# When a transformer layer weighs its values, and when its down weights are loaded

## The edit

The first two loads of w_down wait for the first scores and the last two for the first weighing. In the later groups a tile's weighing comes behind the V projection, and the last tile's scores and weighing come later among the down products; VectorE's order follows. The sum of squares and its root go ahead of other work at the end of a group, in the first group also ahead of the weight gain (`prepare`). The warm-up of TensorE has 12 products of 512 columns instead of 48 of 128.

```diff
@@ -241,6 +241,10 @@
                 sp.dma_start(pre["wup"][:, 4 * c:4 * c + 4],
                              w_up.rearrange("(f p) c -> p f c", p=P)[:, 4 * c:4 * c + 4]).then_inc(wup_in[c], 16)
             for c in range(CC):
+                if c == 0:
+                    sp.wait_ge(sc_done, 1)
+                if c == 2:
+                    sp.wait_ge(av_done, 1)
                 sp.dma_start(pre["wdn"][:, c], w_down[c * P:(c + 1) * P, :]).then_inc(wdn_in[c], 16)
 
             def turn_x(i):
@@ -409,11 +413,11 @@
                 for i in range(TILES):
                     for g in range(PAIRS):
                         down(s, i, g)
-                        if i == 0 and g == 1 and not (isinstance(s, int) and s == 0):
+                        if i == 0 and g == 3 and not (isinstance(s, int) and s == 0):
                             scores(s, 3)
                         if i == 0 and g == 5:
                             turn_sums(s)
-                        if i == 0 and g == 7 and not (isinstance(s, int) and s == 0):
+                        if i == 1 and g == 3 and not (isinstance(s, int) and s == 0):
                             weigh(s, 3)
 
             def group(s):
@@ -425,17 +429,18 @@
                     up(s, 4 * n)
                     project(s, n, 1, 0)
                     up(s, 4 * n + 1)
+                    project(s, n, 2, 2)
                     if n >= 1:
                         weigh(s, n - 1)
-                    project(s, n, 2, 2)
                     up(s, 4 * n + 2)
                     up(s, 4 * n + 3)
                 down_phase(s)
 
             def first_group():
                 pe.wait_ge(consts_made, 5)
-                for n in range(48):
-                    pe.matmul(flat["sc"][:, 0:P], ident[:], ident[:], start=True, stop=True)
+                for n in range(12):
+                    pe.matmul(flat["sc"].rearrange("p (a c) -> p a c", a=4), ident[:],
+                              ident[:].unsqueeze(1).broadcast_to([P, 4, P]), start=True, stop=True)
                 turn_x(0)
                 project_first(0, 0, 1)
                 project_first(0, 1, 0)
@@ -750,12 +755,11 @@
                     q_turn(s, n)
                     k_turn(s, n)
                     h_parts(s, 2 * n)
-                    if n >= 1:
-                        out_turn(s, n - 1)
                     v_first(s, n)
                     v_turn(s, n)
                     h_squares(s, 2 * n)
                     if n >= 1:
+                        out_turn(s, n - 1)
                         add_x(s, n - 1)
 
                 h_parts(s, 7)
@@ -764,25 +768,24 @@
                     ln_stats(s + 1, 0)
                     ln_stats(s + 1, 1)
                 mask(s, 3)
+                sum_squares(s)
                 if more:
                     ln_stats(s + 1, 2)
                     ln_stats(s + 1, 3)
                     ln_var(s + 2, EVERY, 4 * s + 8)
-                sum_squares(s)
+                h_gains(s)
+                final(s, 0)
                 if more:
                     ln_scale(s + 2, EVERY)
                     proj_gains(s + 1)
-                h_gains(s)
-                final(s, 0)
-                if more:
                     normalise(s + 1, 0)
                     normalise(s + 1, 1)
                 out_turn(s, 3)
-                final(s, 1)
                 add_x(s, 3)
                 if more:
                     normalise(s + 1, 2)
                     normalise(s + 1, 3)
+                final(s, 1)
                 final(s, 2)
                 final(s, 3)
 
@@ -846,15 +849,15 @@
                 for p in range(3, 8):
                     h_parts(0, p)
                     h_squares(0, p)
-                prepare()
                 for i in range(TILES):
                     ln_stats(1, i)
+                sum_squares(0)
                 ln_var(2, EVERY, 8)
-                sum_squares(0)
+                h_gains(0)
+                final(0, 0)
+                prepare()
                 ln_scale(2, EVERY)
                 proj_gains(1)
-                h_gains(0)
-                final(0, 0)
                 normalise(1, 0)
                 normalise(1, 1)
                 weight_lo(0, 1)
@@ -1086,9 +1089,9 @@
                     if n:
                         h_add(s, 2 * n)
                 h_add(s, 7)
+                h_pow(s)
                 if more:
                     ln_pow(s + 2, EVERY)
-                h_pow(s)
                 if more:
                     for i in range(TILES):
                         x_lo(s + 1, i)
@@ -1106,8 +1109,8 @@
                 all_max()
                 for p in range(1, 8):
                     h_add(0, p)
+                h_pow(0)
                 ln_pow(2, EVERY)
-                h_pow(0)
                 for i in range(TILES):
                     x_lo(1, i)
```

## The program it belongs to

```python
def _ternary_linear(x, w):
    alpha = jnp.mean(jnp.abs(w))
    w_t = jnp.sign(w) * (jnp.abs(w) > 0.5 * alpha)
    rms = jnp.sqrt(jnp.sum(x * x, -1, keepdims=True)) / jnp.sqrt(d)
    return jnp.einsum('bsd,fd->bsf', x / (rms + 1e-8), w_t)

xn = layernorm(x)
q, k, v = split(xn @ W_qkv + b_qkv)          # each (B, N, 16 heads, 32)
k = softmax(k, axis=-1)
attn = einsum('bnhd,bngd->bnhg', q * 32 ** -0.5, k)
a = einsum('bnhg,bngd->bnhd', attn, v)
h = gelu(_ternary_linear(xn, w_up))          # 512 -> 2048
out = x + a + _ternary_linear(h, w_down)     # 2048 -> 512
```

## Baseline

| | before |
|---|---|
| median of three runs | 1614.82 us |
| the profiled execution | 1617.89 us |
| its span on the core | 1615.8 us |
| TensorE busy | 1592.4 us, 99% |
| VectorE busy | 1055.5 us, 65% |
| ScalarE busy | 708.0 us, 44% |
| GpSimd busy | 346.9 us, 21% |
| granted TensorE clock | 0.998 |

### Its profile

The page is one execution under the profiler, slowest core; times in us unless marked ns, Lnnn a source line. Parts: engine busy times, 40 slices in busy tenths (PEclk is TensorE's granted clock), DMA queues, the critical chain, the costliest instruction groups (busy, mean ns, idle before and its releaser), DMA issues.

```text
span 1615.8 us, 52745 instructions
## 1 busy us (share of the span) xinstructions
PE 1592.4 (99%) x22996; PEld 793.1 (49%) x22996; DVE 1055.5 (65%) x1746; ACT 708.0 (44%) x865; POOL 346.9 (21%) x286
## 2 busy tenths in 40 slices
PE   8989999999999999999999999999999999999999
PEld 4544545545455454544545445454554545445454
DVE  7986757747476574756747577474765747667473
ACT  6264516345263452525435254352534526254351
POOL 2032221211213022131212212112130221312120
PEclk9999999999999999999999999999999999999999
DMA  8021020020200102021020200202001020210200
GB/s 332 29 53 53 29 54 28 11 46 28 55 28 22 42 21 54 28 44 38 3 54 28 54 28 2 54 28 55 28 22 41 22 54 28 42 41 3 53 2 28
DMA packets 94032, 67.33 MB, mean 42 GB/s; under 512 B 73200, under 2 KB 73200, under 8 KB 93296
## 3 DMA queue, kind: packets, MB, share of 16 engines
q1 hardware_dynamic: 93808, 63.72, 14.9%
HBM read 29.10 MB, written 16.78 MB: 28 GB/s over the span
## 4 chain that ended last, share of the span: by engine, by line
PE 96%; DVE 2%; issue 1%; DMA 1%; ACT 0%; SPq 0%; DVEq 0%; ACTq 0%
PE proj L340 29%; PE ud L395 27%; PE ud L356 27%; PE sc L368 5%; PE ov L379 5%; PE proj L326 2%; DMA region<-in_L_attn_W_qkv_dram 1%; PE ud L405 0%; DVE region L563 0%; DVE region L561 0%; DVE region L695 0%; PE tp L299 0%; DVE stats L572 0%; DVE region L554 0%; DVE wdT L555 0%
## 5 line engine op out<-in xcount | busy, mean ns | idle before, releaser
L340 PE MATMUL proj<-wq,xT 128*128 128x512 f16 x2160 | 496.1, 379 | 4.0 <-issue 3.8
L356 PE MATMUL ud<-xT,wuT 128*128 128x512 f16 x2048 | 474.8, 380 | 3.4 <-ACT wq L939 3.4
L395 PE MATMUL ud<-wdT,region 128*128 128x512 f16 x2048 | 452.6, 379 | 1.2 <-DVE hn L721 1.2
L340 PEld LDWEIGHTS proj<-wq,xT 128*128 128x128 f16 x2160 | 206.6, 98 | 253.3 <-issue 10.3
L1078 POOL TENSOR_TENSOR region<-region 128x512 f32<-128x512 f32 x105 | 150.4, 1432 | 763.6 <-DVE region L702 763.6
L356 PEld LDWEIGHTS ud<-xT,wuT 128*128 128x128 f16 x2048 | 196.6, 98 | 237.1 <-issue 4.0
L395 PEld LDWEIGHTS ud<-wdT,region 128*128 128x128 f16 x2048 | 197.8, 98 | 233.9 <-DVE hn L721 1.7
L939 ACT ACTIVATE region<-ud 128x512 f32<-128x512 f32 x240 | 143.3, 597 | 320.8 <-PE ud L356 320.2
L695 DVE SCALAR_TENSOR_TENSOR region<-region 128x1024 f16<-128x1024 f32 x120 | 147.1, 1226 | 178.5 <-ACT region L954 178.5
L633 DVE SCALAR_TENSOR_TENSOR region<-proj,ln,bias 128x512 f32<-128x512 f32 x180 | 132.9, 738 | 89.7 <-PE proj L340 89.7
L737 DVE SCALAR_TENSOR_TENSOR region<-ud,hn,region 128x512 f32<-128x512 f32 x64 | 48.1, 751 | 217.4 <-PE ud L395 216.8
(11 more groups left out here) (121 smaller groups left out, 1174.8 us busy)
## 6 DMA issues: line engine op xcount, KB each, us to landing
out_dram<-region SPq DMA_DIRECT2D x64, 256.0 KB, 2.4
x_next<-in_L_attn_x_dram SPq DMA_DIRECT2D x15, 1024.0 KB, 5.4
region<-in_L_ffn_w_up_dram SPq DMA_DIRECT2D x4, 1024.0 KB, 14.1
region<-in_L_ffn_w_down_dram SPq DMA_DIRECT2D x4, 1024.0 KB, 15.9
region<-in_L_attn_W_qkv_dram SPq DMA_DIRECT2D x3, 1024.0 KB, 9.4
x_next<-in_L_attn_x_dram SPq DMA_DIRECT2D x4, 256.0 KB, 5.8
xT<-xs SPq DMA_TRANSPOSE x60, 2.8
bias<-in_L_attn_b_qkv_dram SPq DMA_DIRECT2D x1, 768.0 KB, 7.2
```

The source lines that it names most:

```text
L340: last = pe.matmul(proj[n % 2][:], xT[:, part, c, i * P:(i + 1) * P], wq16[:, wpart, c, col * C:(col + 1) * C], start=(k == 0), stop=(k == ...
L356: last = pe.matmul(ud[f % 2][:], wuT[:, c, f * P:(f + 1) * P], xT[:, part, c, :], start=(c == 0 and part == 0), stop=(c == CC - 1 and part ...
L395: last = pe.matmul(ud[i % 2][:], hT[:, part, f, i * P:(i + 1) * P], wdT[:, f, :], start=(f == 0 and part == 0), stop=(f == FC - 1 and part ...
```

## On the chip

The kernel needs nearly the same time, 0.24% less.

| | before | after |
|---|---|---|
| median, taken together | 1615.64 us | 1612.12 us |
| ratio, 95% interval | | 0.9976 (0.9969 to 0.9983) |
| the profiled execution | 1617.89 us | 1610.14 us |
| its span | 1615.8 us | 1608.0 us |

The change makes the kernel 3.5 us faster by the medians. The two profiled executions differ by 7.8 us, but not all of that need be the change: in the trace of before TensorE was granted 0.83, 0.93 and 0.89 of its clock in 30 to 40, 90 to 100 and 100 to 110 us, after it 1.00 throughout. By an estimate from these figures that is (0.17 + 0.07 + 0.11) x 10 = 3.5 us of the 7.8. Such stretches come and go: over the 20 executions of the kernel after, the mean clock lies between 0.997 and 1.000.

A forecast was written before the change was run, and what follows sets the result against it. TensorE, busy 99% of the span, was taken to set the time. Held-back loads 2.5 us, plus earlier sum of squares 1.2, minus later weight gain 0.3, gave 3.4 us: from 1614.8 to 1611.4 us, range 1608.0 to 1614.8.

The forecast's parts named there:

- The shorter warm-up: Ahead of the first group: fewer, wider warm-up products, expected to be hidden behind the first layer norm, with no gain counted.
- The new order of the later groups: Later groups: moving the weighing and the last tile's scores reorders work nobody waited for, so about 0 gain.
- the 6.3 us put down to no engine: Later 15 groups: 3.8 us ahead of projections, 2.5 ahead of scores, read as waits for TensorE's own instructions; none counted.
- The loads of w_down: First group's scores and weighing: holding these loads back removes 2.5 us of 3.36 us of stops, read as late instructions.
- The sum of squares: End of first group: moved ahead of the weight gain and layer norm's variance, it removes TensorE's 1.21 us wait; 1.2 us gained.
- the slower side of the forecast: Sum of squares 0.3 us late in each of 16 groups, late w_down cancels its saving: about 1618 us; slower 0.09.
- The later weight gain: End of first group: gain comes some 4 us later, last low half was only about 2 us early; 0.3 us lost.

## Afterwards

### Why the forecast held, and why most of its reasons did not

The forecast was 1611.4 us, 3.4 us faster; measured were 1612.12 and 3.5. The direction and the sum were right, but of the terms only one was: that the sum came out was luck. It put the whole gain into the first group and about nothing into the later ones; by the two traces the groups behind the first bring 2.8 us, 14 times 0.20.

The main cause of the gain is the one item that was dismissed in half a sentence. **The shorter warm-up** was called hidden behind the first layer norm. Its time is hidden, but it has 72 TensorE instructions fewer (36 products, each with its weight load), and so everything behind it lies elsewhere in the packets of 256 in which instructions are fetched. With the shorter warm-up alone the kernel took 1608.47 us against 1618.55, ratio 0.9941: the stops that belong to no engine, at the head of the loop (the first projection of the next group) and in the last tile's scores, fell from 6.3 to 0.3 us, 204 instruction packets were fetched instead of 217, and a group took 97.47 us instead of 98.15. With 140 tiny warm-up products, 184 instructions more than before but exactly 256 more than the shorter warm-up, the kernel took 1610.9 us against 1616.43, ratio 0.9964, and a group 97.48 us, with 205 packets, one more ahead of the loop. So it is the place of the loop in the packets that counts.

**Where most of that went.** The changed kernel has the same 204 packets, yet 97.95 us a group and 6.0 us of stops at the head of the loop. That is 0.48 us x 14 = 6.7 us given back. With TensorE's whole order put back to the old one the stops stayed at 5.6 us (1611.24 us, ratio 0.9971), and with the loads' waits taken out at 6.2 us. So they come with the new order of VectorE and GpSimd at the end of a group (the sum of squares, its gain and the first output ahead of the next group's layer norm), the only part of the change that is left inside the loop. This is by elimination: that order was not run alone with the shorter warm-up. The traces show how it stops TensorE. The next group's last transposes are issued 1.0 us later, 7.2 instead of 8.2 us ahead of the end of the down products. An instruction packet that started 2.9 us ahead with the shorter warm-up alone now starts only when the transposes and the output store behind them are through, 2.0 to 2.5 us ahead, and each stop ends 1.7 to 1.9 us after that packet has landed. No run moved the transposes alone.

**The new order of the later groups** was put at about 0, because TensorE waited for no engine there, and none of the 6.3 us put down to no engine was counted. That step failed. The new order alone, with the old warm-up, took 1615.14 us against 1618.55, ratio 0.998: the stops of 0.2 to 0.5 us in the last tile's scores went, those at the head rose from 3.8 to 4.8 us. With the shorter warm-up this gain is no longer to be had, since that one removes the same stops. The gains don't add: 0.59% and 0.20% alone, 0.24% in the whole change.

**The loads of w_down.** The prediction took 2.5 us of the 3.36 us of stops in the first scores and weighing as gained by holding the loads back. That step failed. With these waits alone the kernel took 1617.26 us, ratio 0.9997: the stop stood at the same scores, 1.84 us instead of 2.96, and the weighing stopped for 2.10. With all loads at the start and the shorter warm-up the first scores ran through, and the weighing behind them stopped for 0.84. So the load traffic makes such a stop longer, but it is the place in the packets that decides where TensorE has to wait for a packet. And a stop pushed on came back in the changed kernel: 2.91 us in the fourth scores, beside the next group's 1 MB of tokens.

**The sum of squares** ahead of the layer norm's variance was put at 1.2 us. This term was right: the wait of 1.21 us is gone, and the second down tile follows at once. In the 15 groups behind it no wait for that sum appears, so the slower side of the forecast did not come about.

**The later weight gain** was charged with 0.3 us. This term was too large: the last low half of the weights ends at 134.23 us, the projection starts at 135.95 without a stop, so it costs nothing.

A sum of 3.4 us was thus met by luck: 2.5 us of it did not exist, and two larger effects of opposite sign were not in it.

### What to carry to other kernels

Where TensorE is busy 99% and what is left is idle time that belongs to no engine, the instruction stream can itself be a limit. An edit that only changes the number of instructions ahead of a loop can be worth more than the reordering that it comes with; try it alone before crediting anything else. Test the parts of a change one by one, since two parts that remove the same stops don't add, and look at where a removed stop comes back.

### What the runs showed of the hardware

- **The place of the loop in the instruction packets is worth 0.6%.** A packet has 16.4 KB (3.34 MB in 204). A shift by 256 instructions left the group's time as it was (97.47 and 97.48 us) and brought one packet more, so a packet is 256 instructions, and a scores or weighing block, 128 products and 128 weight loads in the trace, uses up as many in 1.22 us. The Trainium skill, "Runtime: NRT & Kernel Launch", section "Instruction fetch mechanics", states that instructions come in blocks of 16 KiB, 256 instructions, and that crossing a block is mostly hidden. The trace agrees on the size; on the hiding the measurement differs, with stops of 0.2 to 0.5 us in the scores of 9 groups and 2.96 us in the first.
- **The stop at the head of the loop comes only when the loop goes round.** The loop runs through groups 1 to 14. Group 15, the last, is written out behind it, and ahead of it TensorE goes straight on (chain of waits of the kernel after):

```profile
1499.89 7.55 PE ud L399 x35
1507.44 2.59 PE proj L344 x12
```

  The same section of the Trainium skill says that a taken branch breaks the fetching ahead, where its target is not among the blocks at hand. The trace agrees that the stop hangs on the branch: 13 stops for 13 times round. It is no fixed price, since the shorter warm-up alone has only one above 0.1 us.
- **An instruction packet can come late behind other transfers.** With the new order on VectorE and the shorter warm-up, in six kernels, the packet ahead of the head of the loop started within 0.25 us of the end of the transposes and the output store, 2.0 to 2.7 us ahead of the end of the down products. With the shorter warm-up alone these transfers were through 3.5 us ahead, and the packet started at 2.9 at 12 of 13 turns.
- **A stop costs more than its idle time.** After one, the first projection takes 2.76 us instead of 2.59, and the scores 1.12 + 0.31 instead of 1.22 us.
- **A stop early in the kernel can cost clock as well.** In the trace of before, the 2.96 us stop was followed by a stretch at a lower clock (0.83 over 30 to 40 us, of which 3.4 us at half), in which eight projection products took 5.33 us instead of 3.63 (chain of waits of the kernel before):

```profile
29.62 5.33 PE proj L326 x8
```

  It doesn't always come: behind the 2.91 us stop of the kernel after the clock stayed at 1.00.
